# One gather step in eight of a graph network's last layer, fetched by one-hot products on TensorE

**Trace summary.** The page is one execution under the profiler, slowest core; times in us unless marked ns, Lnnn a source line. Parts: engine busy times, 40 slices in busy tenths (PEclk is TensorE's granted clock), DMA queues, the critical chain, the costliest instruction groups (busy, mean ns, idle before and its releaser), DMA issues.

```text
span 2169.2 us, 32334 instructions
## 1 busy us (share of the span) xinstructions
PE 1361.1 (63%) x8095; PEld 1147.3 (53%) x8096; DVE 1189.8 (55%) x2886; ACT 515.1 (24%) x1010; POOL 942.8 (43%) x964
## 2 busy tenths in 40 slices
PE   4554899986566666666528877589944444344445
PEld 2333788876454454545427764589933333333333
DVE  5755788856554444444588896687742233332234
ACT  1233333334111111111104875300011111111112
POOL 1000000003777777777806510100057777777773
PEclk9555899997655555555558998899955555555556
DMA  3112555523555555555514861024434333333332
GB/s 87 65 50 83 172 165 171 167 66 119 147 157 158 159 156 155 156 158 157 153 32 124 254 178 46 1 76 143 128 105 106 104 105 106 105 101 106 106 105 65
DMA packets 283027, 260.23 MB, mean 120 GB/s; under 512 B 34018, under 2 KB 260662, under 8 KB 282678
## 3 DMA queue, kind: packets, MB, share of 16 engines
q1 hardware_dynamic: 245846, 168.61, 25.6%
q0 software_dynamic: 37088, 90.44, 16.5%
HBM read 188.77 MB, written 70.15 MB: 119 GB/s over the span
## 4 chain that ended last, share of the span: by engine, by line
POOL 19%; PE 15%; issue 8%; DVE 7%; ACT 1%; POOLq 0%; DMA 0%; DVEq 0%; ACTq 0%
POOL gath L591 19%; PE ps L1965 5%; PE ps L1726 5%; DVE scratch L1192 1%; PE ps L1739 1%; PE ps L1944 1%; PE ps L1937 1%; DVE stat L698 1%; DVE qkv L417 0%; DVE key L1183 0%; PE ps L1928 0%; PE ps L1612 0%; DVE score L1192 0%; PE ps L1656 0%; DVE mv L701 0%
## 5 line engine op out<-in xcount | busy, mean ns | idle before, releaser
L591 POOL DMA_INDIRECT gath<-qv_rows,idx_stage x440 | 425.2, 966 | 641.0 <-DMA qv_rows<-qkv 507.3
L591 POOL DMA_INDIRECT gath<-h_rows,idx_stage x440 | 419.2, 953 | 357.9 <-DMA h_rows<-h 224.1
L1726 PE MATMUL ps<-onehot,gath 128*128 128x128 f32 x880 | 227.8, 441 | 329.3 <-DVE onehot L720 220.5
L1726 PEld LDWEIGHTS ps<-onehot,gath 128*128 128x128 f32 x880 | 195.9, 328 | 361.8 <-issue 361.8
L1394 DVE TENSOR_TENSOR gath<-gath 128x512 f32<-128x512 f32 x110 | 77.3, 702 | 389.1 <-DMA gath<-h_rows,idx_stage 389.1
L1875 PE MATMUL ps<-qkv,hT 128*128 x880 | 221.6, 432 | 83.8 <-ACT hT L1510 83.5
L720 DVE TENSOR_SCALAR onehot<-iota_node,dloc 128x128 f32<-128x128 f32 x1124 | 251.9, 295 | 19.3 <-PE ps L1726 17.0
L1875 PEld LDWEIGHTS ps<-qkv,hT 128*128 128x128 f32 x880 | 191.1, 320 | 124.7 <-issue 124.4
L1161 DVE TENSOR_TENSOR hT<-ps,gath 128x512 f32<-128x512 f32 x110 | 76.1, 692 | 270.6 <-issue 203.3
L1612 PE MATMUL ps<-ident,onehot 128*128 128x128 f32 x444 | 120.7, 426 | 125.8 <-DVE onehot L720 125.8
L1487 ACT ACTIVATE qkv<-ps 128x800 uint16 x152 | 127.2, 837 | 266.7 <-PE ps L1805 266.7
(11 more groups left out here) (295 smaller groups left out, 1702.0 us busy)
## 6 DMA issues: line engine op xcount, KB each, us to landing
gath<-sums_rows SPq DMA_DIRECT2D x200, 200.0 KB, 2.9
sums_rows<-qkv SPq DMA_DIRECT2D x152, 200.0 KB, 1.9
v_park<-gath SPq DMA_DIRECT2D x110, 256.0 KB, 3.2
gath<-v_park SPq DMA_DIRECT2D x110, 256.0 KB, 3.9
gath<-in_edge_attr SPq DMA_DIRECT2D x440, 64.0 KB
gath<-qv_rows,idx_stage POOLq DMA_INDIRECT x440
gath<-h_rows,idx_stage POOLq DMA_INDIRECT x440
qv_rows<-qkv SPq DMA_DIRECT2D x5, 640.0 KB, 3.5
```

Of the source, the lines that this page charges most:

```text
L591: pool.indirect_dma_start(gath[:, i, 0:width], None, table[:, :], bass.IndirectOffsetOnAxis(ap=idx_stage[:, j // RING, i:i + 1], axis=0)). ...
L1726: i = pe.matmul(acc[:, bass.DynSlice(at[u], P)], m if by_feature else o, o if by_feature else m, start=False, stop=False, skip_group_check ...
```

**Old kernel.**

| what | value |
|---|---|
| median of three | 2175.35 us (2174.57 to 2176.19) |
| the profiled execution's own time | 2171.2 us |
| its span | 2169.2 us |
| TensorE (PE) busy | 1361.1 us, 63% |
| VectorE (DVE) busy | 1189.8 us, 55% |
| ScalarE (ACT) busy | 515.1 us, 24% |
| GpSimd (POOL) busy | 942.8 us, 43% |
| the last layer's 440 gathers (L591) | 419.2 us busy, mean 953 ns |

**Computes.**

```python
edge_index = jnp.stack([src, dst])
...
h = jnp.maximum(_layernorm(x, axis=-1), 0.0)
x = x + _L3_gnn_ref(h, edge_index, edge_attr_128, ...)

def _L3_gnn_ref(x, edge_index, edge_attr, W1, b1, gamma, beta, W2, b2):
    msg = jax.nn.relu(x[src] + edge_attr)
    aggr = jax.ops.segment_sum(msg, dst, num_segments=x.shape[0])
    h = x + aggr
    h = jax.nn.relu(h @ W1 + b1)
    mean = jnp.mean(h, axis=0)
    var = jnp.var(h, axis=0)
    h = (h - mean) * jax.lax.rsqrt(var + BN_EPS) * gamma + beta
    return h @ W2 + b2
```

**Modification.** In every odd group GpSimd gathers three steps; the fourth (55 steps of 440) is fetched by TensorE. The source numbers of those steps are laid out as 55 float32 rows in device memory (`edge_src`), and SyncE spreads each over all partitions into one of five slots. VectorE compares a row with the node numbers of all 25 windows in one instruction of 3200 columns; TensorE multiplies the 25 one-hots by `h`, half of them beside each group of a pair; ScalarE copies the product to the place where the gathered rows would have been. The selectors are made two pairs ahead and multiplied one pair ahead. The four one-hots of the targets become one instruction of 512 columns. Semaphores of an earlier stage are renamed and shared.

```diff
--- before.py
+++ after.py
+PAIRS_E = NG // 2
+BPAIRS = UNROLL // 2
+PICK = 2 * U - 1
...
+        edge_src = nc.dram_tensor("edge_src", [PAIRS_E, P], F32, kind="Internal").ap()
...
+        node_of = sb("node_of", [P, NW])
+        edge_src_rows = sb("edge_src_rows", [PAIRS_E, P])
...
+        picked_src = [score[:, i * P:(i + 1) * P] for i in range(BPAIRS)]
+        sel_home = [bufA, bufB, bufA, bufB, bufC]
...
+        def over_edge_groups(eng, body):
+
+            for j in range(UNROLL):
+                body(0, j, True, False)
+            with eng.Fori(1, BODIES - 1) as k:
+                for j in range(UNROLL):
+                    body(k, j, False, False)
+            for j in range(UNROLL):
+                body(BODIES - 1, j, False, True)
+
+        def pair_of(k, j):
+
+            return k * BPAIRS + j // 2
+
+        def by_pool(j):
+
+            return U - j % 2
...
+                if r == AFTER_TABLES + 10:
+                    sp.wait_ge(sem("params_ready"), 5)
+                    sp.dma_start(edge_src[:, :], edge_src_rows[:, :]).then_inc(sem("edge_src_out"), 16)
...
+            def load_sources(pair, place):
+                sp.dma_start(picked_src[place], edge_src[bass.DynSlice(pair, 1), :].rearrange("a e -> (a e)").partition_broadcast(P)).then_inc(sem(f"ring_in_lo{place}"), 16)
...
+                if w == RAWS - 1:
+                    sp.wait_ge(sem("edge_src_out"), 16)
+                    for i in range(BPAIRS):
+                        load_sources(i, i)
...
-            def load_edges(k, j, first, attr=None):
+            def load_edges(k, j, first, last, attr=None):
...
+                if j % 2 and not last:
+                    hold(sp, sem("selectors_made"), ROUNDS + pair_of(k, j) + 1, "sp")
+                    load_sources(pair_of(k, j) + BPAIRS, j // 2)
...
+            pool.iota(node_of[:, :], [[P, NW]], base=0, channel_multiplier=1, **imp).then_inc(sem("consts"), 1)
...
-                    for u in range(U):
+                    for u in range(U if phase == 0 else by_pool(j)):
                         i = j % RING * U + u
                         pool.indirect_dma_start(gath[:, i, 0:width], None, table[:, :],
...
+                v.tensor_copy(edge_src_rows[:, :], ps[0:PAIRS_E, B7:B7 + P]).then_inc(sem("params_ready"), 1)
...
-            def add_edges(k, j, first):
+            def select_rows(landed, home):
+
+                row = picked_src[home]
+                v.wait_ge(sem(f"ring_in_lo{home}"), BODIES * 16 + landed * 16)
+                v.tensor_tensor(sel_home[home].rearrange("p (b e) -> p b e", b=NW), row.unsqueeze(1).to_broadcast([P, NW, P]),
+                                node_of[:, :].unsqueeze(2).to_broadcast([P, NW, P]), ALU.is_equal).then_inc(sem("selectors_made"), 1)
+
+            for i in range(2):
+                select_rows(1, i)
+
+            def add_edges(k, j, first, last):
                 g = k * UNROLL + j
                 if not (first and j < RING):
                     hold(v, sem("e_summed"), g + 1 - RING, "v")
-                make_onehot(onehot[:, j % RING, :], g, sem("e_onehot"))
-                v.wait_ge(sem(f"gathered{j % RING}"), all_gathered(1, k, j))
+                v.tensor_tensor(onehot[:, j % RING, :].rearrange("p (u c) -> p u c", u=U), iota_node[:, :].unsqueeze(1).to_broadcast([P, U, P]),
+                                dloc[:, bass.DynSlice(g * U, U)].unsqueeze(2).to_broadcast([P, U, P]), ALU.is_equal).then_inc(sem("e_onehot"), 1)
+                if j % 2:
+                    v.wait_ge(sem("selection_copied"), ROUNDS + pair_of(k, j) + 1)
+                v.wait_ge(sem(f"gathered{j % RING}"), edges_gathered(k, j))
                 v.wait_ge(sem(f"ring_in{j % RING}"), BODIES * 16 + slot_uses(k, j) * 16 * U)
                 v.tensor_tensor(ring[j % RING], ring[j % RING], gath_lo[j % RING], ALU.add).then_inc(sem("e_added"), 1)
-            over_groups(v, add_edges)
+                ahead = j // 2 + 2
+                if j % 2 and not (last and ahead >= BPAIRS):
+                    v.wait_ge(sem("selected"), ROUNDS + pair_of(k, j) + 1)
+                    select_rows(k + 1 + ahead // BPAIRS, ahead % BPAIRS)
+            over_edge_groups(v, add_edges)
...
-            def relu_edges(k, j, first):
+            def relu_edges(k, j, first, last):
                 stage_in(k, j, first, sem("e_added"))
+                if j % 2 == 0:
+                    a.wait_ge(sem("selected"), ROUNDS + pair_of(k, j) + 1)
+                    a.activation(gath_lo[(j + 1) % RING][:, U - 1, :], ps[:, B7:B7 + D], ACT.Copy).then_inc(sem("selection_copied"), 1)
...
+                pe.wait_ge(sem("step_tables"), 4)
+                i = pe.matmul(ps[0:PAIRS_E, B7:B7 + P], srcS[:, PICK:NS:2 * U], ident[:, :], start=True, stop=True)
...
-            sum_groups(1, by_vector("e_onehot"), sem("e_summed"), True, lambda j, u: gath[:, j % RING * U + u, D:2 * D],
-                       lambda k, j: pe.wait_ge(sem("e_relu"), k * UNROLL + j + 1))
+            HALF_BLOCKS = [range(0, NW // 2), range(NW // 2, NW)]
+
+            def pick(pair, home, blocks):
+
+                if blocks[0] == 0:
+                    pe.wait_ge(sem("selectors_made"), ROUNDS + pair + 1)
+                    pe.wait_ge(sem("selection_copied"), ROUNDS + pair)
+                for b in blocks:
+                    i = pe.matmul(ps[:, B7:B7 + D], sel_home[home][:, b * P:(b + 1) * P], h[:, b, :], start=b == 0, stop=b == NW - 1)
+                if blocks[-1] == NW - 1:
+                    i.then_inc(sem("selected"), 1)
+
+            def sum_edges(k, j, first, last):
+                g = k * UNROLL + j
+                ahead = j // 2 + 1
+                if not (last and ahead >= BPAIRS):
+                    pick(pair_of(k, j) + 1, ahead % BPAIRS, HALF_BLOCKS[j % 2])
+                pe.wait_ge(sem("e_onehot"), g + 1)
+                pe.wait_ge(sem("e_relu"), g + 1)
+                at = columns(k, j)
+                for u in range(U):
+                    i = pe.matmul(acc[:, bass.DynSlice(at[u], P)], gath[:, j % RING * U + u, D:2 * D], onehot[:, j % RING, u * P:(u + 1) * P],
+                                  start=False, stop=False, skip_group_check=True)
+                i.then_inc(sem("e_summed"), 1)
+
+            for blocks in HALF_BLOCKS:
+                pick(0, 0, blocks)
+            over_edge_groups(pe, sum_edges)
```

More of the change, by code:

```diff
@@ L345, in over_groups, with edges_gathered @@
                     halfway()
+        def over_edge_groups(eng, body):
[10 more added lines that the diff above has]
+            return U - j % 2
+        def edges_gathered(k, j):
+            per_body = by_pool(0) + by_pool(1)
+            here = by_pool(j) if j < RING else per_body
+            return (NG // RING) * 16 * U + (k * per_body + here) * 16
         def odd_groups(k, j):
@@ L375, in gnn_kernel @@
         FIRST_LOADS = INDEX_LOADS + 16 * 2
-        CONSTS = 19
+        CONSTS = 20
         def sort_tiles(eng, half, body):
@@ L477, in _ @@
             for r in range(ROUNDS):
-                sp.wait_ge(sem("sums_copied"), r + 1)
+                sp.wait_ge(sem("selection_copied"), r + 1)
                 sp.dma_start(sums_rows[r * P:(r + 1) * P, :], stage_u16[r % STAGES_U]).then_inc(sem(f"sums_stored{r % STAGES_U}"), 16)
+                if r == AFTER_TABLES + 10:
+                    sp.wait_ge(sem("params_ready"), 5)
+                    sp.dma_start(edge_src[:, :], edge_src_rows[:, :]).then_inc(sem("edge_src_out"), 16)
                 w, past = divmod(r - 1 - LATEST, WROUNDS)
@@ L529, in load_edges @@
                     sp.dma_start(ring[j % RING][:, u, :], attr[bass.DynSlice(r, P), :]).then_inc(sem(f"ring_in{j % RING}"), 16)
+                if j % 2 and not last:
+                    hold(sp, sem("selectors_made"), ROUNDS + pair_of(k, j) + 1, "sp")
+                    load_sources(pair_of(k, j) + BPAIRS, j // 2)
             with sp.If_ne(flag, 0):
-                over_groups(sp, lambda k, j, first: load_edges(k, j, first, edges_sorted))
+                over_edge_groups(sp, lambda k, j, first, last: load_edges(k, j, first, last, edges_sorted))
             with sp.Else():
-                over_groups(sp, lambda k, j, first: load_edges(k, j, first, t['edge_attr_128']))
+                over_edge_groups(sp, lambda k, j, first, last: load_edges(k, j, first, last, t['edge_attr_128']))
             for b in range(NB):
@@ L659, in by_node @@
                                             bass.IndirectOffsetOnAxis(ap=slot_row[:, w:w + 1], axis=0)).then_inc(picked, 16)
-            pool.wait_ge(sem("params_ready"), 4)
+            pool.wait_ge(sem("params_ready"), 5)
             pool.tensor_tensor(h[:, :, :], h[:, :, :], rows[:, 0:1, :].to_broadcast([P, NW, D]), ALU.add).then_inc(sem("biases_in"), 1)
@@ L1027, in _ @@
                 if r >= PAIRS:
-                    v.wait_ge(sem("rounds"), r + 1 - PAIRS)
+                    v.wait_ge(sem("selected"), r + 1 - PAIRS)
```

(23 more changed lines are left out.)

**Predicted.** The prediction took GpSimd's chain of one gather after another to bound the last layer's loop, with added work beside it. It summed 2175.35 - 69.0 + 3 = 2109.3, said as 2109 us, range 2099 to 2135.

**Effect.** New time over old: 1.0426, so slower.

The changed kernel took 2267.49 us (median of four, 2267.23 to 2267.66) against 2174.96 us of the kernel before in the same comparison: ratio 1.0426, 95% interval 1.0408 to 1.0444, or +92.5 us. The forecast was 2109 us, faster.

What follows compares the result with a forecast made beforehand.

Steps and rivals of the forecast that it cites:

- A gather less in each odd group: Last layer's gather loop: 55 of 440 gathers at 1.255 us each leave the chain, saving 69.0 us.
- VectorE's added work: Last layer's gather loop: comparison at most 4.4 us, with four 512-column passes 7.2 us per pair, under 8.79 us.
- TensorE, at 7.95 us of products per pair: Last layer's gather loop: 25 one-hot and 8 sum products fill 90% of a pair, so high clock is granted.
- 3 us for the start and the set-up: Allowance of 3 us for TensorE's low-clock start behind 25 products and small added set-up steps.
- The strongest way to the slower side: Gather loop: clock stays 0.50, TensorE takes 17.1 us per pair, about 2564 us; slower overall had chance 0.07.

**Why the prediction was wrong.**

**The main cause: VectorE's comparison of 3200 columns, which reads two tensors in SBUF, held up one of GpSimd's gathers each time.** The forecast was 2109 us and the time 2267.49 us. Each of the 55 comparisons lasts 3.48 us, and the gather that starts under one took 3.74 us on average in place of 0.945: 153.8 us, all on the chain of gathers that sets the time. Another 13.2 us of delay lie in gathers beside the 512-column one-hots (10.2 us) and additions, and in the layer's first gather. With the comparison cut to one window of the 25 the kernel took 2123.94 us, against 2185.51 us of the kernel before on the same chip (ratio 0.9704). With a one-input reduction of the same 3.48 us in its place it took 2108.27 us, ratio 0.9636. Put alone into the old kernel, the comparison cost 134 us (2319.55 against 2185.51 us, one run).

The account closes to within 4 us over all profiled kernels. The excess is what all gathers of the last layer took beyond 0.945 us each:

| kernel | span, us | excess, us | span less excess, us |
|---|---|---|---|
| before | 2169.2 | 3.4 | 2165.8 |
| before, comparison added | 2317.5 | 148.3 | 2169.2 |
| changed | 2265.6 | 167.0 | 2098.6 |
| changed, comparison in 25 pieces | 2222.3 | 125.5 | 2096.8 |
| changed, comparison of one window | 2124.3 | 23.8 | 2100.5 |
| changed, one-input instruction | 2104.6 | 6.6 | 2098.0 |

The first row is the kernel before in its first profile. Beside the experiments its spans were 2181.9 to 2195.4 us; the gathers' excess in the table does not explain this, and the reason stays open.

Point by point:

- *A gather less in each odd group saves 55 x 1.255 = 69.0 us on the chain.* Right in mechanism and size: without the excess the changed kernel is 2165.8 - 2098.6 = 67.2 us shorter.
- *VectorE's added work, at most 4.4 us per pair beside other passes, lies beside the chain because it fits into the time of a pair.* This is the step that failed. The instruction did fit, at 3.48 us. But it was priced as work of VectorE alone, with the gathers assumed to keep their 1.255 us. In the loop they took 1.686 us on average, idle time included. An engine with idle time still lengthened another engine's instruction.
- *TensorE, at 7.95 us of products per pair, would be granted the high clock and would not set the loop.* Right where it counts: the clock was about 0.9 at 73 to 74% busy, and 1.00 at 88% busy in the kernel with the one-input instruction. A selecting product took (362.5 + 26.1) / 1375 = 0.283 us in place of 0.238, but 25.6 us of this are waits for the comparison's result, so 0.264 us of work, some of it below the full clock. TensorE still waited for rows. With the one-input instruction TensorE was 87.7% busy, 7.8 us of a pair's 7 x (0.962 + 0.305) = 8.87 us, close to the 7.95 us forecast.
- *3 us for the start and the set-up.* Of this 0.9 us is seen ahead of the first gather and 0.7 us behind the last. It is too small to be told from scatter: the first gather started anywhere from 1584.6 to 1588.8 us in the six profiles.
- *The strongest way to the slower side was a clock that stays low, about 2564 us.* It did not happen, and a gather held by VectorE, the loss that did happen, was not among the ways considered.

The trace before held the sign. The first gather of the layer ran under an addition of 3200 columns with two inputs in SBUF and took 2.34 us, 0.87 us past the addition's end (1584.35 + 3.48 = 1587.83; 1586.36 + 2.34 = 1588.70). Timeline of the kernel before:

```profile
1584.35 3.48 DVE L1385 TENSOR_TENSOR x<-x,rows 128x3200 f32<-128x3200 f32 x1
...
1586.36 2.34 POOL L591 DMA_INDIRECT gath<-h_rows,idx_stage  x1 [224.13 <-DMA h_rows<-h]
...
1589.00 0.94 POOL L591 DMA_INDIRECT gath<-h_rows,idx_stage  x1 [0.30 <-issue]
```

Such an instruction occurs in the last layer once, so it costs 1.4 us. The change makes 55 like it. The earlier gather loop showed it more plainly, with its counterpart beside it: a multiplication of 3200 columns from two SBUF inputs, then a reduction that reads 3200 columns from one.

```profile
516.51 3.49 DVE L1079 TENSOR_TENSOR scratch<-qkv 128x3200 f32<-128x3200 f32 x1 [5.46 <-ACT qkv L1505]
516.90 3.95 POOL L591 DMA_INDIRECT gath<-qv_rows,idx_stage  x1 [0.30 <-issue]
520.04 3.49 DVE L1081 TENSOR_REDUCE score_loop<-scratch 128x200 f32<-128x3200 f32 x1
521.15 0.94 POOL L591 DMA_INDIRECT gath<-qv_rows,idx_stage  x1 [0.30 <-issue]
```

The Trainium skill, page "SBUF — State Buffer", section "Who interferes with whom", states that a VectorE instruction with two SBUF inputs contends with a GpSimd instruction that reads SBUF. The same page of the Trainium skill, section "SBUF: two separate sides", adds that whichever starts first gets the shared pair of ports for the whole instruction while the other fully blocks. The traces agree as to a gather, whose index list `idx_stage` lies in SBUF, when it starts second: it ended 0.82 us after the comparison, and beside the one-input reduction it kept 0.94 us. They do not show the other direction: in the changed kernel 54 of the 55 comparisons started while a gather was under way and still took 3.48 us. The section "Who interferes with whom" of the Trainium skill's page also tells of a probe in which `tensor_tensor` did not stall a DMA; here 55 of GpSimd's indirect ones were held. In both points the measurement decides.

**What to carry to other kernels.**

When work is moved to an engine with idle time, ask also what its instructions do to the instructions of its neighbours: under a chain of indirect gathers, one long VectorE instruction with two SBUF inputs can cost most of its length (here 2.8 us of 3.48), whatever VectorE's busy share. Look in the trace before for one instruction of the same kind and length and read the gather that starts under it. A reduction with one input and the same length cost nothing here, and neither did multiplications with one of two inputs in PSUM. Cutting the instruction into 25 adjacent pieces still left 125.5 us of excess.

**What the runs showed of the hardware that was not expected.**

- Only the start of a gather is exposed. In the changed kernel the gather of 1802.94 was under way when the comparison began at 1803.75 and kept its 0.94 us; the one of 1804.19 took 3.86 us. Each of the 55 held gathers ended 0.82 us after its comparison.
- Short two-input instructions do it too. In the kernel before, the gather at 1609.02, which started 0.05 us after a 128x512 addition had begun, took 1.46 us. In the changed kernel the 43 gathers that started under a 512-column one-hot took 1.18 us on average.
- A row of adjacent two-input instructions can hold a gather longer than any one of them: 5.35 us across 25 instructions of 0.29 us and the one behind them, and once 10.36 us, while 132 of 157 gathers passed beside such rows almost unhindered.
- One SBUF input is not safe for every operation. The reductions held no gather, but a TENSOR_SCALAR of 3586 bf16 columns that reads one tensor and two constants did. In the kernel with the comparison in 25 pieces, one began 0.12 us into a gather of the earlier layer, and the gather lasted 2.02 us and ended 0.82 us past it; what sets it apart from the reductions was not tested:

```profile
586.02 2.02 POOL L638 DMA_INDIRECT gath<-qv_rows,idx_stage  x1 [0.30 <-issue]
586.14 1.08 DVE L1192 TENSOR_SCALAR hT<-keep 128x3586 bf16<-128x3586 bf16 x1
```

- TensorE's granted clock was 0.50 at 41% busy, about 0.9 at 73 to 74% and 1.00 at 88%, in three forms of the same loop. The added products thus took less of TensorE's time than they would have at the old clock: the eight recorded instructions of a group's sum took 2.07 us in the old loop and 1.06 us in the kernel with the one-input reduction. None of this shortened the kernel, as TensorE does not set the loop.
